# Attention block on one core: the first six query tiles queued by hand for each engine, batch 1's channel statistics on ScalarE, value bias through the folded product, values six tiles behind

## The edit

The slots of tiles 0 to 5 are taken out of the loop and written out as a list for each engine (`FILL = 6`). On TensorE the first piece of t is 256 columns in place of 128; the scores of tiles 1 and 2 stand ahead of the first value tiles, and the shift terms of tiles 0 to 3 (`query_terms`), which came as a last column of each value tile, are 24 matmuls of one column. The bias of the values goes through `w32`, a copy of the folded product, in place of a product with `bv`. Channel statistics of batch 0's first chunk and of both chunks of batch 1 are made on ScalarE, by sums and sums of squares. Both pieces of t for batch 1's first half are made at tile 7, where one was made at tile 5 and one at tile 6. The value product begins 6 slots behind for the first 32 halves and 7 behind for the others. The loads that only keep TensorE busy are 7 and 10 in place of 5, 6 and 8.

```diff
-    LAG = 7
-    END = 4 * (HALVES - 1) + LAG + 5
-    T_AT = {1: (0, 0, 1), 2: (0, 1, 1), 5: (1, 0, 0), 6: (1, 1, 0)}
+    FILL = 6
+    START = [4 * H + (FILL if H < B else FILL + 1) for H in range(HALVES)]
+    END = START[-1] + 5
+    def schedule(b):
+        if b == 0:
+            return dict(t={7: [(1, 0, 0), (1, 1, 0)]}, stats={}, group=None, normalise=None, high={})
+        return dict(t={1: [(0, 0, 1)], 2: [(0, 1, 1)], 5: [(1, 0, 0)], 6: [(1, 1, 0)]}, stats={0: 0, 1: 1}, group=1,
+                    normalise=2, high={2: 0, 3: 1})
...
@@ block.scalar
+            def channel_sum(n, x, scratch):
+                nc.scalar.activation(scratch, x, ACT.Copy, accum_out=xsum[:, n:n + 1]).then_inc(astep, 1)
...
+            def channel_square(n, c, x, scratch):
...
+                nc.scalar.activation(scratch, x, ACT.Square, bias=nmean[:, n:n + 1],
+                                     accum_out=xsquare[:, n:n + 1]).then_inc(astep, 1)
...
@@ block.vector
-            for c in range(CK):
-                channel_stats(0, c)
+            channel_stats(0, 1)
             group_stats(0)
...
             maximum(0)
+            dve.wait_ge(terms_done, 1)
+            V.tensor_scalar(dquery[:, 0:TERMS], bank_of("query_terms")[:, 0:TERMS], dconst[:, :], unscale[:, 0:1], ALU.add,
+                            ALU.mult).then_inc(dq_ready, 1)
+            top_logit(0)
+            logit_shift(0)
             scale_from(1)
...
+            for m in range(CK):
+                t_low(0, m, 0)
+            maximum(1)
...
@@ block.tensor
-            keep_busy(6)
             largest_everywhere(0)
-            keep_busy(8)
+            keep_busy(10)
...
+            half_scores(0, 0)
+            t_piece(0, 0, 0)
+            half_scores(0, 1).then_inc(scores_done, 1)
+            pe.wait_ge(dcol_ready, 1)
+            for k in range(TERMS):
+                at = slice(k * P, (k + 1) * P)
+                last = split_product(bank_of("query_terms")[:, k:k + 1],
+                                     lambda c: n_hi[:, 0, c, at], lambda c: n_lo[:, 0, c, at],
+                                     lambda c: w2_hi[:, c, C:VW], lambda c: w2_lo[:, c, C:VW], CK)
+            last.then_inc(terms_done, 1)
+            t_piece(0, 1, 0)
+            largest_everywhere(1)
+            scores(1)
+            scores(2)
+            for k in range(2):
+                v_piece(0, k)
+            scores(3)
+            for m in range(CK):
+                t_piece(0, m, 1)
+            for k in range(2, GT):
+                v_piece(0, k)
+            for g in range(GT, FILL):
+                scores(g)
+                v_piece(0, g)
+            v_piece(0, FILL)
-            for g in range(END):
+            for g in range(FILL, END):
                 b, i = divmod(g, QT)
                 if g < SLOTS:
                     scores(g)
-                    if g == 0:
-                        largest_everywhere(1)
-                        pe.wait_ge(factor_ready, 2)
-                        v_piece(0, 0)
-                        for m in range(CK):
-                            t_piece(0, m, 0)
...
```

More of the change, by code:

```diff
@@ L28, in attention_program, with t_pieces_at @@
     SLOTS = B * QT
+    FIRST = 2 * P
     HALVES = 2 * B
-    LAG = 7
-    END = 4 * (HALVES - 1) + LAG + 5
-    T_AT = {1: (0, 0, 1), 2: (0, 1, 1), 5: (1, 0, 0), 6: (1, 1, 0)}
[L39 to L42, removed]
+    TERMS = 4
+    FILL = 6
+    START = [4 * H + (FILL if H < B else FILL + 1) for H in range(HALVES)]
+    END = START[-1] + 5
+    PARTS, RESULTS, STORES = {}, {}, {}
+    for H in range(HALVES):
+        for k, (c, part) in enumerate([(0, 0), (0, 1), (1, 0), (1, 1)]):
+            PARTS[START[H] + k] = (H, c, part)
+            if part == 1:
+                RESULTS[START[H] + k + 1] = (H, c)
+        if H % 2 == 1 and H < HALVES - 1:
+            STORES[max(START[H] + 4, SLOTS if H == HALVES - 3 else 0)] = H // 2
+    def schedule(b):
[3 more added lines that the diff above has]
+                    normalise=2, high={2: 0, 3: 1})
+    PLAN = [schedule(b) for b in range(B)]
     LOAD_AT = 1
+    def t_pieces_at(g):
+        b, i = divmod(g, QT)
+        return [(b + ahead, m, h) for ahead, m, h in PLAN[b]["t"].get(i, ()) if b + ahead < B] if g < SLOTS else []
     x_v = x.rearrange("b (c p) h w -> b p c (h w)", p=P)
     out_v = out.rearrange("b (c p) h w -> b p c (h w)", p=P)
-    pieces, uses = {}, []
+    pieces, uses = {}, [("query_terms",)]
     def will_make(*what, bank=True):
@@ L56, in will_make @@
             uses.append(what)
-    will_make("first")
-    will_make("v", 0, 0)
+    for m in range(CK):
+        will_make("first", m, bank=False)
     for m in range(CK):
         will_make("t", 0, m, 0, bank=False)
[L62 to L66, removed]
+    for k in range(2):
+        will_make("v", 0, k)
+    for m in range(CK):
+        will_make("t", 0, m, 1, bank=False)
+    for k in range(2, FILL + 1):
+        will_make("v", 0, k)
+    for g in range(FILL, SLOTS):
+        for what in t_pieces_at(g):
+            will_make("t", *what)
+        if g < SLOTS - 1:
             will_make("v", *divmod(g + 1, QT))
@@ L107, in attention_program @@
         w2_lo = sb("w2_lo", [P, CK, VW], f16)
+        xsum = sb("xsum", [P, 3], f32)
+        xsquare = sb("xsquare", [P, 3], f32)
+        nmean = sb("nmean", [P, 3], f32)
         rowmax = sb("rowmax", [P, 2, CK], f32)
@@ L186, in attention_program @@
         gstep = sem("gstep")
+        astep = sem("astep")
+        chan_clear = sem("chan_clear")
+        dcol_ready = sem("dcol_ready")
+        terms_done = sem("terms_done")
         wide_ready = sem("wide_ready")
@@ L229, in t_place @@
             if (b, h) == (0, 0):
[L230 to L235, removed]
+                return slice(FIRST, HALF), ps_o[m][:, 0:HALF - FIRST]
+            at = slice(h * HALF, (h + 1) * HALF)
+            return at, ps_o[m][:, :] if b == 0 else bank_of("t", b, m, h)[:, :]
+        SPANS = (slice(0, FIRST), slice(FIRST, HALF), slice(HALF, N))
         LAST_PARTS = [(c, 0, HALF) for c in range(CK)] + [(c, HALF, N) for c in range(CK - 1)]
         LAST_PARTS += [(CK - 1, HALF, HALF + HALF // 2), (CK - 1, HALF + HALF // 2, N)]
[L242 to L250, removed]
         @block.sync
@@ L285, in _ @@
                     load(b + XRING - 2)
[L286 to L290, removed]
+                if g in STORES:
+                    b = STORES[g]
+                    sp.wait_ge(res_ready, 2 * CK * (b + 1))
+                    sp.dma_start(out_v[b], ximg[:, b % XRING, :, :]).then_inc(stored[b % XRING], 16)
             r = (B - 1) % XRING
@@ L316, in add_bias @@
                     pool.wait_ge(bout_ready, 1)
+                    pool.wait_ge(nlo0[2], 1)
+                    pool.wait_ge(plo_ready, GT)
                 else:
@@ L328, in _ @@
             inverse_deviation(0)
+            add_bias(0)
             for b in range(1, B):
@@ L381, in _ @@
             nc.scalar.activation(nwb[:, :, :].rearrange("p s c -> p (s c)"), ps_x[1][:, 0:2 * C], ACT.Copy).then_inc(nwb_ready, 1)
+            spare = [prob[:, GT - 2, :], prob[:, GT - 1, :]]
+            act.wait_ge(chan_clear, 1)
+            act.wait_ge(x0_loaded[0], 16)
+            channel_sum(0, ximg[:, 0, 0, :], norm32[:, 0, :])
+            channel_square(0, 0, ximg[:, 0, 0, :], norm32[:, 0, :])
+            act.wait_ge(x_loaded[1], 16)
+            channel_sum(1, ximg[:, 1, 0, :], spare[0])
             split_high0(0)
@@ L386, in _ @@
             split_high0(1)
-            act.wait_ge(piece_done, pieces["first",] + 1)
+            act.wait_ge(w2_done, 1)
+            nc.scalar.activation(w32[:, :, :], w2_place, ACT.Copy).then_inc(w32_ready, 1)
             act.wait_ge(tbias_ready, 1)
             for m in range(CK):
-                last = nc.scalar.activation(t_hi[:, 0, m, 0:P], bank_of("first")[:, m * P:(m + 1) * P], ACT.Identity,
-                                            bias=tbias[:, m:m + 1])
-            last.then_inc(piece_hi, 1)
+                act.wait_ge(piece_done, pieces["first", m] + 1)
+                nc.scalar.activation(t_hi[:, 0, m, 0:FIRST], ps_o[m][:, 0:FIRST], ACT.Identity,
+                                     bias=tbias[:, m:m + 1]).then_inc(piece_hi, 1)
@@ L393, in _ @@
             split_high0(2)
+            channel_square(1, 0, ximg[:, 1, 0, :], spare[0])
+            channel_sum(2, ximg[:, 1, 1, :], spare[1])
+            channel_square(2, 1, ximg[:, 1, 1, :], spare[1])
+            for m in range(CK):
+                t_high(0, m, 0)
+            exponent(0)
             act.wait_ge(factor_ready, 2)
             for k in range(CK):
-                nc.scalar.activation(w2_hi[:, k, 0:C], w2_place[:, k, :], ACT.Copy,
+                nc.scalar.activation(w2_hi[:, k, 0:C], w32[:, k, :], ACT.Copy,
@@ L397, in _ @@
                                      scale=fcols[:, 1, k:k + 1]).then_inc(w2hi_ready, 1)
-            for g in range(SLOTS + 1):
+            exponent(1)
```

(228 more changed lines are left out.)

46 lines of the change are left out of this document (24 added, 22 removed).

## The program it belongs to

```python
h = group_norm(x, norm_w, norm_b)                   # 8 groups of 32 channels
qkv = einsum('bchw,oc->bohw', h, qkv_w) + qkv_b
q, k, v = split(qkv, 3, axis=1)                     # each (B, N, C) or (B, C, N)
attn = softmax(einsum('bqc,bck->bqk', q, k) * C**-0.5)
h = einsum('bqk,bkc->bqc', attn, v)
out = x + einsum('bchw,oc->bohw', h, proj_w) + proj_b
```

## Baseline

| what | value |
|---|---|
| time, median of 3 runs | 1704.17 us (1703.62 to 1704.17) |
| profiled execution: its own time, and its span in the trace | 1703.9 us, 1702.2 us |
| TensorE matmul (PE) busy | 1686.5 us, 99% of the span |
| VectorE (DVE) busy | 1294.4 us, 76% |
| ScalarE (ACT) busy | 856.1 us, 50% |
| GpSimd (POOL) busy | 258.4 us, 15% |
| PE in the chain that ended last | 98% of the span |

### Profiler output for the unedited kernel

How to read it: one execution, slowest core, us unless ns; L and a number is a source line. 1 busy time by engine, 2 the same in 40 slices (tenths; PEclk the granted TensorE clock), 3 DMA queues, 4 the chain that set the end, 5 groups by cost and what they waited for, 6 DMA issues and landing times.

```text
span 1702.2 us, 23336 instructions
## 1 busy us (share of the span) xinstructions
PE 1686.5 (99%) x8548; PEld 840.8 (49%) x8548; DVE 1294.4 (76%) x2814; ACT 856.1 (50%) x1229; POOL 258.4 (15%) x164
## 2 busy tenths in 40 slices
PE   8899999999999999999999999999999999999999
PEld 4444445544444544544444544454454544444454
DVE  6877777777777787777777777877777777778764
ACT  3555545555455554455554455544555544555542
POOL 0211101111011111011111111110111110111100
PEclk8999999999999999999999999999999999999999
DMA  2656565555665555555566555555655556555555
GB/s 80 116 110 133 126 131 121 121 106 130 128 133 108 108 131 126 129 128 115 105 134 126 135 108 110 126 129 125 135 104 108 137 124 136 106 117 120 105 106 117
DMA packets 559363, 203.94 MB, mean 120 GB/s; under 512 B 541969, under 2 KB 542225, under 8 KB 559250
## 3 DMA queue, kind: packets, MB, share of 16 engines
q1 hardware_dynamic: 559104, 202.45, 56.1%
q10 hardware_dynamic: 146, 0.01, 0.0%
HBM read 34.61 MB, written 33.55 MB: 40 GB/s over the span
## 4 chain that ended last, share of the span: by engine, by line
PE 98%; DVE 1%; ACT 1%; issue 0%; DVEq 0%
PE ps_s L711 38%; PE ps_x L711 19%; PE ps_o L781 13%; PE ps_o L783 13%; PE ps_o L782 13%; PE ps_o L711 0%; DVE negmax L483 0%; ACT prob L365 0%; PE ps_s L804 0%; PE ps_x L697 0%; DVE t_lo L466 0%; PE ps_x L796 0%; PE ps_s L821 0%; ACT t_hi L356 0%; DVE norm L460 0%
## 5 line engine op out<-in xcount | busy, mean ns | idle before, releaser
L373 ACT ACTIVATE p_hi<-prob,inverse 128x1024 f16<-128x1024 f32 x256 | 294.0, 1148 | 401.8 <-DVE inverse L507 401.8
L365 ACT ACTIVATE prob<-ps_s,shift,unscale 128x1024 f32<-128x1024 f32 x256 | 308.2, 1204 | 259.0 <-DVE shift L496 259.0
L711 PE MATMUL ps_s<-n_hi,t_hi 128*128 128x512 f16 x1024 | 389.6, 380 | 5.6 <-DVE t_lo L466 2.5
L483 DVE TENSOR_REDUCE negmax<-ps_s 128x1 f32<-128x1024 f32 x256 | 312.3, 1220 | 108.3 <-PE ps_s L711 108.3
L711 PE MATMUL ps_s<-n_hi,t_lo 128*128 128x512 f16 x1024 | 389.5, 380 | 0.0
L711 PE MATMUL ps_s<-n_lo,t_hi 128*128 128x512 f16 x1024 | 389.4, 380 | 0.0
L781 PE MATMUL ps_o<-pt_hi,v_hi 128*128 128x512 f16 (+1 forms) x1024 | 387.2, 378 | 0.0
L782 PE MATMUL ps_o<-pt_lo,v_hi 128*128 128x512 f16 (+1 forms) x1024 | 387.2, 378 | 0.0
L783 PE MATMUL ps_o<-pt_hi,v_lo 128*128 128x512 f16 (+1 forms) x1024 | 387.2, 378 | 0.0
L512 DVE SCALAR_TENSOR_TENSOR p_lo<-prob,inverse,p_hi 128x1024 f16<-128x1024 f32 x256 | 327.8, 1280 | 1.2 <-ACT p_hi L373 1.2
L311 POOL TENSOR_TENSOR n_lo<-norm,n_hi 128x1024 f16<-128x1024 f32 x62 | 132.0, 2129 | 322.4 <-ACT n_hi L343 322.4
(11 more groups left out here) (112 smaller groups left out, 1717.9 us busy)
## 6 DMA issues: line engine op xcount, KB each, us to landing
ximg<-in_x SPq DMA_DIRECT2D x31, 1024.0 KB, 5.3
out<-ximg SPq DMA_DIRECT2D x31, 1024.0 KB, 4.8
pt_hi<-p_hi SPq DMA_TRANSPOSE x256, 3.0
pt_lo<-p_lo SPq DMA_TRANSPOSE x256, 3.1
ximg<-in_x SPq DMA_DIRECT2D x2, 512.0 KB, 5.5
out<-ximg SPq DMA_DIRECT2D x3, 256.0 KB, 3.6
wqk<-in_qkv_w SPq DMA_DIRECT2D x1, 512.0 KB, 4.3
wv<-in_qkv_w SPq DMA_DIRECT2D x1, 256.0 KB, 6.0
```

The lines of the kernel that those rows point to most:

```text
L365: nc.scalar.activation(prob[:, j, :], ps_s[g % 2][:, :], ACT.Exp, bias=shift[:, j:j + 1], scale=unscale[:, 0:1], accum_out=rowsum[:, j:j + ...
L373: nc.scalar.activation(p_hi[:, j, :], prob[:, j, :], ACT.Copy, scale=inverse[:, j:j + 1]).then_inc(phi_ready, 1)
L483: V.tensor_reduce(negmax[:, g % GT:g % GT + 1], ps_s[g % 2][:, :], AX.X, ALU.max, negate=True).then_inc(max_ready, 1)
L711: last = T.matmul(dst, lhs(k), rhs(k), start=(n == 1), stop=(n == 3 * chunks))
```

## Timing with the edit

The edit saved 0.62% of the run time.

| | before | after |
|---|---|---|
| median of 6 runs | 1703.89 us (1703.21 to 1704.35) | 1693.19 us (1692.22 to 1694.33) |
| ratio, 95% interval | | 0.9938 [0.9925, 0.9951] |
| profiled execution: time, span | 1703.9 us, 1702.2 us | 1692.33 us, 1690.4 us |
| PE, DVE, ACT busy | 1686.5, 1294.4, 856.1 us | 1679.6, 1284.0, 864.5 us |

The kernel is 10.7 us faster. The six executions of the kernel after fall into two groups: three with a mean granted clock of 1.000 took 1692.2 to 1692.4 us, three with 0.999 took 1694.0 to 1694.3 us. The median lies between them, and the profiled execution is one of the first three.

A forecast was written before the change was run, and what follows sets the result against it. TensorE sets the pace after the fill, VectorE within it. From at most 13 us, less 1.3 us for a moved projection and some remaining waits, it estimated 10.7 us saved: 1704.2 - 10.7 = 1693.5 us, range 1689.5 to 1699 us.

The forecast's parts named there:

- only the fill counts: Up to tile 6's scores at 63.78 us; from 200 to 400 us TensorE is always busy and loses no product.
- the value weights and the clock: TensorE in the fill: waits of 3.5, 2.5 and 1.5 us, 7.5 together, plus 6.8 us of lost clock around them.
- the two upper bounds: Limits on the saving in the fill: 14 us from TensorE's waits and clock, 13 us from VectorE.
- The first, 14 us: TensorE in the fill: 7.5 us of waits plus 6.8 us of lost clock, some of it on idle time.
- The second bound, 13 us: VectorE in the fill: 10 us idle in three 10 us stretches, plus some 3 us of statistics moved to ScalarE.
- VectorE's sum of work paces the fill: In the fill, VectorE was said to set the pace, giving the bound of 13 us in all.
- taking batch 1's statistics off VectorE: In the fill, batch 1's statistics move to ScalarE, credited as worth some 3 us more.
- the waits that stay: Counted against the gain: some waits stay; the prediction itself gave them no size.
- a piece of t that moves behind tile 6: Projection of batch 1's first half, made before tile 6 until now, comes after it: 1.3 us against the gain.
- The way to lose: First 32 halves: values six behind come before their transposes land, 0.5 us each, 16 us; near 1709 us. Slower: chance 0.05.

## Review

### Why the prediction was right, and which of its steps missed

**The main cause of the measured outcome is the order of the queues in the fill**, the stretch up to tile 6, in which TensorE still waits; it makes about half of the gain. With the scores of tiles 1 and 2 ahead of the first value products, TensorE no longer waits 3.5 us for the value weights, and in the profiled execution its granted clock no longer falls. With the first two value tiles alone put back first (and the other engines' work on their weights with them), the kernel took 1698.51 us: 5.2 of the 10.7 us were lost, TensorE waited 2.9 us for the weights, and the mean granted clock from 20 to 30 us fell to 0.88. The executions of that kernel at a mean clock of 1.000 took 1695.8 us, 3.5 us more than the kernel after at the same clock, so part of the loss is the order and part the clock. The other way round, the kernel before with nothing but matmuls that nobody reads in its waits gained 3.4 us, its order of work unchanged: the clock is a loss of its own beside the waits. The other half of the gain is spread over parts that are not shown singly: with the values seven slots behind, the statistics or the prologue put back, each alone, 2.3, 1.7 and 1.1 us were lost, and the intervals of all three overlap that of the whole change.

**Right: only the fill counts.** The prediction left out the long stretch behind the fill, as TensorE is saturated there. From 200 to 400 us it is busy throughout at a clock of 1.00, before and after.

**Right in kind: the value weights and the clock.** The prediction set 7.5 us of waits and at most 6.8 us of lost clock as what could be had. The 3.5 us wait and the 1.5 us wait for the exponentials are gone, the wait for the low parts of the keys' product (2.5 us) is 1.3 us, and in the profiled execution the granted clock is 1.00 from 20 to 40 and from 50 to 60 us, where it was 0.75, 0.74 and 0.83. It is not so in every execution: three of six had a mean clock of 0.999 and took 1.9 us more than the three with 1.000.

**Wrong: the two upper bounds.** The first, 14 us, took three waits of TensorE for all of them. The kernel before has three more of over 1 us in the fill, 3.6 us together:

```profile
PE ps_s L711 <- DVE t_lo L623: 1.4, 1, 1.4
PE ps_x L711 <- DVE m_lo L616: 1.1, 1, 1.1
PE ps_o L711 <- issue: 1.1, 1, 1.1
```

The waits for `m_lo` and `t_lo` begin at 17.5 and 19.5 us, and it is behind them that the clock fell from 21.4 to 25 us (a mean of 0.53); in the kernel after they are 0.2 us each, and the third is gone. The second bound, 13 us, took VectorE's idle time and the statistics for what the fill could lose. From the first product of t to the scores of tile 6 the kernel before takes 63.78 - 18.69 = 45.1 us and the kernel after 45.46 - 15.45 = 30.0 us, 15.1 us less and so more than that bound. That VectorE's sum of work paces the fill is not borne out either: with the values put back first it has the same work in another order, and 5.2 us are lost.

**Wrong in size: the statistics.** The prediction credited some 3 us for taking batch 1's statistics off VectorE, which is the time that they take there. With them put back the kernel took 1694.96 us, 1.7 us of the gain less (1.3 us by the profiled spans). In the kernel after VectorE is idle for 1.3 us ahead of tile 5's maximum, and with the statistics put back it is not: its idle time took up most of the rest.

**Left out of the sum: the prologue.** The stretches that the prediction added up begin at 20 us. But the first product of t starts at 15.45 us in place of 18.69, 3.2 us earlier: two more matmuls that only keep TensorE busy ahead of the folding of the weights, six fewer ahead of the first maximum, and half of batch 0's statistics on ScalarE. With these three put back the kernel took 1694.41 us, 1.1 us of the gain less, where its profiled execution lost 2.5 us; part of the 3.2 us is chance, as the folding's eight matmuls took from 1.90 to 3.76 us in the profiled executions.

**Wrong in size: the waits that stay.** The prediction took 1.3 us off the 13 us for a piece of t that moves behind tile 6, and the step from there to 10.7 us leaves 1.0 us for waits that stay, a figure that no row gives. New waits behind tile 6 came to 4.6 us: 1.6 us for the low part of batch 1's image, made by GpSimd, 2.1 us for a value tile's low part, which VectorE made late, and 0.5 and 0.4 us more.

**So the number is in part luck.** The prologue and the waits left off the list gave more than was counted, the new waits and the statistics took more than was allowed, and that these nearly balance could not be read from the sum. The median of 1693.19 us itself lies between two groups of executions, at 1692.3 and 1694.2 us.

**The way to lose did not come.** The prediction's strongest way to be slower was that values six behind would wait for their transposes. TensorE waits for one once, 0.4 us, in the whole execution. Seven behind throughout took 1695.09 us, 2.3 us of the gain less, with the wait for batch 1's image at 3.2 in place of 1.6 us: the earlier values fill what would be idle time. That difference is within the intervals; only the order of the values is set apart from the whole change by its interval, and narrowly (0.9955 to 0.9979 against 0.9925 to 0.9951).

### What to carry to other kernels

Where one engine is saturated for the whole of a long loop, look at its whole wait list for the fill: each wait there is paid once, and can be paid again in a lower clock behind it (here behind waits of 3.5, 2.2 and 1.4 us of the kernel before, but not behind 1.6 and 2.1 us in the profiled execution of the kernel after), so work that needs nothing new belongs ahead of work that waits for a long chain. When a change lets an engine run ahead, ask which wait comes next: here tile 6 came 18.3 us earlier, and 4.6 of them were lost to waits behind it, the most of it for the next image and a value tile, which were ready later than TensorE now wanted them. And begin the sum where the two programs first differ, not where the long stage begins.

### What the runs showed of the hardware

In this stretch VectorE's instructions with two tensors in SBUF stand still while GpSimd subtracts. The timeline of VectorE of the kernel after, and the one of GpSimd (start, us):

```profile
53.50 1.22 DVE L552 TENSOR_REDUCE negmax<-ps_s 128x1 f32<-128x1024 f32 x1
54.75 0.27 DVE L559 TENSOR_SCALAR ntop<-negmax,unscale,dquery 128x1 f32<-128x1 f32 x1
55.06 1.05 DVE L565 TENSOR_TENSOR shift<-ntop,dquery 128x1 f32<-128x1 f32 x1
56.03 3.23 DVE L581 SCALAR_TENSOR_TENSOR p_lo<-prob,inverse,p_hi 128x1024 f16<-128x1024 f32 x1
```

```profile
53.97 4.21 POOL L331 TENSOR_TENSOR n_lo<-norm,n_hi 128x1024 f16<-128x1024 f32 x2 [2.74 <-ACT n_hi L364]
```

The sum of one element a partition, `shift`, takes 1.05 us where its median over the 256 tiles is 0.16 us, and ends at 56.1 us, when the first of the two subtractions ends; `p_lo` takes 3.23 us where its median is 1.28 and ends 1.1 us after the second. The maximum, which reads PSUM, and `ntop`, with one tensor in SBUF, keep their times beside the same subtraction. With the prologue put back and with the values seven behind, the two took 1.05 and 3.23 us again, beside the same pair of subtractions. That is 0.9 + 1.95 = 2.8 us of VectorE, and the value tile that TensorE waits 2.1 us for stands behind it. The Trainium skill, SBUF — State Buffer, section "SBUF: two separate sides", says that of a VectorE instruction with two SBUF inputs and a GpSimd instruction that reads SBUF, the one that starts first has the shared ports for its whole length and the other is blocked; the trace agrees, with these 1.05 and 3.23 us. Whether the 2.1 us go away with the subtraction elsewhere was not tried.
